# The int8 matrix is fetched once, its rounding goes to GpSimd, and mask steps and the end are rearranged

### What does this kernel compute?

```python
xn = layernorm(x)                                       # x: 96 x 1024
x = x + gnn(xn) + mix(xn)
#   gnn: q = xn wq, k = xn wk, v = xn wv; then a second projection of each (wiq, wik, wiv);
#        softmax(q2 k2^T / 8 + mask), 16 heads of 64; times v2, times wo
#        mask: 96 x 96, scattered from 3072 edges and four edge weights
#   mix: linear attention on a layernorm of xn (1024 x 3072 qkv, out_w), a layernorm, a gelu layer of 128
lhs = layernorm(x)
lhs_scale = max(abs(lhs), rows) / 127
rhs_scale = max(abs(rhs), columns) / 127                # rhs: 1024 x 1024
q_lhs = clip(round(lhs / lhs_scale), -127, 127)
q_rhs = clip(round(rhs / rhs_scale), -127, 127)
x = x + (q_lhs @ q_rhs) * lhs_scale * rhs_scale
```

### What does the change do?

The fetch with columns on partitions and the tensor of scales in memory are gone. A chunk of rhs is now laid out with the eight row blocks innermost. For each of the four chunks VectorE takes the maximum over the row blocks in a partition, GpSimd reduces it over the partitions (partition_all_reduce, 128 x 256), VectorE makes scale and inverse, one chunk is multiplied on VectorE and three on GpSimd, ScalarE adds the rounding constant, and GpSimd subtracts it, turns the layout and clips. GpSimd also adds the biases, which were added by accumulating DMAs. The ring has six slots, a parts buffer is shared. The mask steps of VectorE move from behind the edge sums to behind the third LayerNorm, and scale and low-weight steps are put in other places of its queue. At the end the rounding of one half goes to ScalarE, clips of that half go to the eviction, the last quarter is done in two parts of 128 columns, and one store goes out on another queue.

```diff
-RING = 5
+RING = 6
...
+FFN_PARTS = ((6, 0, 0, QUARTER), (7, 1, 0, QUARTER), (2, 2, 0, QUARTER), (3, 3, 0, P), (0, 3, P, P))
...
-TAIL_WARM = 24
+TAIL_WARM = 20
...
+                if c == 9:
+                    load_rhs(0)
+                if c == 11:
+                    load_rhs(1)
+            for c in range(3):
                 cs = slice(c * QUARTER, (c + 1) * QUARTER)
-                if c < 2:
-                    sp.wait_ge(ev("out_ready_pool"), c + 1)
-                else:
-                    sp.wait_ge(ev("out_ready"), c - 1)
+                sp.wait_ge(ev("out_ready_pool"), c + 1)
                 sp.dma_start(out[:, cs], x1_rows[:, cs]).then_inc(ev("out_stored"), 16)
...
+            def max_partitions(c):
+                pool.wait_ge(ev("rhs_pmax"), c + 1)
+                t = ramax[:, c % 2, :]
+                pool.partition_all_reduce(t, t, P, bass.bass_isa.ReduceOp.max).then_inc(ev("rhs_amax"), 1)
+            def scale_rhs(c):
+                pool.wait_ge(ev("rhs_inv"), c + 1)
+                st = rhs_stage[:, c % 2, :].rearrange("p (n k) -> p n k", k=KT)
+                pool.tensor_tensor(st, st, rinv[:, c % 2, :].unsqueeze(2).to_broadcast([P, QUARTER, KT]), ALU.mult)\
+                    .then_inc(ev("rhs_scaled"), 1)
+            def round_rhs(c):
+                pool.wait_ge(ev("rhs_magic"), c + 1)
+                pool.tensor_scalar(rhs_q[:, c, :].rearrange("p (k n) -> p k n", k=KT),
+                                   rhs_stage[:, c % 2, :].rearrange("p (n k) -> p k n", k=KT), -ROUND, INT8_MAX,
+                                   ALU.add, ALU.min).then_inc(ev("rhs_rounded"), 1)
+            def clip_rhs(c):
+                pool.wait_ge(ev("rhs_rounded"), c + 1)
+                pool.tensor_scalar(rhs_q[:, c, :], rhs_q[:, c, :], -INT8_MAX, None, ALU.max).then_inc(ev("rhs_clipped"), 1)
             pool.wait_ge(ev("edge_ps"), 1)
-            pool.dma_start(rhs_stage[:, 0, :], rhs_cols[0]).then_inc(ev("rhs_full0"), 16)
+            pool.dma_start(outb_rows, row_vectors[4]).then_inc(ev("biases_loaded"), 16)
+            pool.dma_start(bo_rows, row_vectors[2]).then_inc(ev("biases_loaded"), 16)
+            max_partitions(0)
+            max_partitions(1)
+            pool.wait_ge(ev("kf_rows"), 2)
+            pool.dma_start(b2_rows, row_vectors[3]).then_inc(ev("biases_loaded"), 16)
             pool.wait_ge(ev("ln_done"), 2)
             pool.wait_ge(ev("xn_tr"), 2)
-            pool.dma_start(xn_rows[:, :], row_vectors[4], accum_op=ALU.add).then_inc(ev("xn_outb"), 16)
-            pool.wait_ge(ev("kf_rows"), 2)
-            pool.dma_start(rhs_stage[:, 1, :], rhs_cols[1]).then_inc(ev("rhs_full1"), 16)
-            pool.dma_start(base_rows[:, :], row_vectors[2], accum_op=ALU.add).then_inc(ev("base"), 16)
+            pool.wait_ge(ev("biases_loaded"), 48)
+            pool.tensor_tensor(xn_rows[:, :], xn_rows[:, :], outb_rows, ALU.add).then_inc(ev("xn_outb"), 1)
+            scale_rhs(1)
+            pool.tensor_tensor(base_rows[:, :], base_rows[:, :], bo_rows, ALU.add).then_inc(ev("base"), 1)
             pool.wait_ge(ev("mk_feat"), 1)
             pool.memset(kv_ext, 0.0).then_inc(ev("kv_zero"), 1)
+            for c in range(2):
+                pool.wait_ge(ev("base" if c else "xn_outb"), 1)
+                round_rhs(c)
+                pool.wait_ge(ev("rhs_rounded"), c + 1)
+                pool.dma_start(rhs_stage[:, c, :], rhs[c + 2]).then_inc(ev(f"rhs_full{c + 2}"), 16)
+            pool.tensor_tensor(base_rows[:, :], base_rows[:, :], b2_rows, ALU.add).then_inc(ev("base"), 1)
+            clip_rhs(0)
+            clip_rhs(1)
+            max_partitions(2)
+            max_partitions(3)
+            scale_rhs(2)
+            scale_rhs(3)
+            pool.wait_ge(ev("y1_rows"), 2)
+            pool.wait_ge(ev("base"), 2)
+            pool.tensor_tensor(base_rows[:, :], base_rows[:, :], y1_rows[:, :], ALU.add).then_inc(ev("base"), 1)
+            pool.wait_ge(ev("base"), 2)
             for c in range(2, 4):
-                pool.wait_ge(ev("rhs_amax"), c - 1)
-                pool.dma_start(rhs_stage[:, c % 2, :], rhs_cols[c]).then_inc(ev(f"rhs_full{c % 2}"), 16)
-            for c in range(2):
-                pool.wait_ge(ev("rhs_amax"), c + 3)
-                pool.dma_start(rhs_stage[:, c, :], rhs[c]).then_inc(ev(f"rhs_full{c}"), 16)
-            pool.wait_ge(ev("base"), 16)
-            pool.dma_start(base_rows[:, :], row_vectors[3], accum_op=ALU.add).then_inc(ev("base"), 16)
-            pool.wait_ge(ev("rhs_rounded"), 1)
-            pool.dma_start(rhs_stage[:, 0, :], rhs[2]).then_inc(ev("rhs_full0"), 16)
-            pool.wait_ge(ev("y1_rows"), 2)
-            pool.wait_ge(ev("base"), 32)
-            pool.dma_start(base_rows[:, :], y1_rows[:, :], accum_op=ALU.add).then_inc(ev("base"), 16)
-            pool.wait_ge(ev("rhs_rounded"), 2)
-            pool.dma_start(rhs_stage[:, 1, :], rhs[3]).then_inc(ev("rhs_full1"), 16)
-            for c in range(2):
+                round_rhs(c)
+                clip_rhs(c)
...
-            def round_rhs(c):
+            def lift_rhs(c):
                 act.wait_ge(ev("rhs_scaled"), c + 1)
                 st = rhs_stage[:, c % 2, :]
                 A.activation(st, st, ACT.Copy, bias=ROUND).then_inc(ev("rhs_magic"), 1)
-                act.wait_ge(ev("rhs_magic"), c + 1)
-                A.activation(rhs_q[:, c, :], st, ACT.Copy, bias=-ROUND).then_inc(ev("rhs_rounded"), 1)
...
-            high_weights(8, 10)
+            high_weights(8, 9)
+            lift_rhs(0)
+            high_weights(9, 10)
             act.wait_ge(ev("chunk_done"), chunk_count("mq", 1))
             add_bias((0, 1), 0, mqT, "mqb", "mqT")
...
+            high_weights(14, 16)
             act.wait_ge(ev("mq_neg"), 1)
             A.activation(expT[:, :, :], negT[:, :, :], ACT.Exp).then_inc(ev("mq_exp"), 1)
-            high_weights(14, 16)
+            lift_rhs(1)
...
-            round_rhs(0)
+            high_weights(22, 24)
             deviation(2)
             A.activation(warm[:, 3:4], eps[:, :], ACT.Exp).then_inc(ev("warm"), 1)
-            round_rhs(1)
             act.wait_ge(ev("chunk_done"), chunk_count("k2", 1))
             add_bias((0, 1), 0, k2T, "bik", "k2T")
-            round_rhs(2)
+            lift_rhs(2)
             act.wait_ge(ev("chunk_done"), chunk_count("k2", 3))
             add_bias((0, 1), 1, k2T, "bik", "k2T")
-            round_rhs(3)
+            lift_rhs(3)
...
-            act.wait_ge(ev("q8_tr"), 2)
+            act.wait_ge(ev("lq"), 4)
+            A.activation(xl_rows[:, 0:HALF], xl_rows[:, 0:HALF], ACT.Copy, bias=ROUND).then_inc(ev("lq_magic_a"), 1)
+            act.wait_ge(ev("lq_magic_a"), 1)
+            A.activation(q_rows[:, 0:HALF], xl_rows[:, 0:HALF], ACT.Copy, bias=-ROUND).then_inc(ev("q_rows_a"), 1)
+            act.wait_ge(ev("q8_tr_b"), 1)
...
+                dve.wait_ge(ev(f"rhs_full{c}"), 16)
+                V.tensor_reduce(ramax[:, c % 2, :], rhs_stage[:, c % 2, :].rearrange("p (n k) -> p n k", k=KT), AX.X, ALU.max,
+                                apply_absolute_value=True).then_inc(ev("rhs_pmax"), 1)
+            def scale_columns(c):
+                dve.wait_ge(ev("rhs_amax"), c + 1)
+                sc = rscale[:, c * QUARTER:(c + 1) * QUARTER]
+                V.tensor_scalar(sc, ramax[:, c % 2, :], ABSMAX_FLOOR, 1.0 / INT8_MAX, ALU.max, ALU.mult)\
                     .then_inc(ev("rhs_scale"), 1)
-                dve.wait_ge(ev("rhs_scale"), 1)
-                V.reciprocal(rsc8[:, 1, :], rsc8[:, 0, :]).then_inc(ev("rhs_scale"), 1)
+                dve.wait_ge(ev("rhs_scale"), c + 1)
+                V.reciprocal(rinv[:, c % 2, :], sc).then_inc(ev("rhs_inv"), 1)
             def scale_rhs(c):
-                st = rhs_stage[:, c % 2, :].rearrange("p (k n) -> p k n", k=KT)
-                dve.wait_ge(ev(f"rhs_full{c % 2}"), 16 * (c // 2 + 3))
-                dve.wait_ge(ev("rinv_rows"), 16)
-                V.tensor_tensor(st, st, rinv[:, c * QUARTER:(c + 1) * QUARTER].unsqueeze(1).to_broadcast([P, KT, QUARTER]),
-                                ALU.mult).then_inc(ev("rhs_scaled"), 1)
-            def clip_rhs(c):
-                dve.wait_ge(ev("rhs_rounded"), c + 1)
-                V.tensor_scalar(rhs_q[:, c, :], rhs_q[:, c, :], INT8_MAX, -INT8_MAX, ALU.min, ALU.max)\
-                    .then_inc(ev("rhs_clipped"), 1)
-            for r in range(3):
-                duplicates(r)
+                st = rhs_stage[:, c % 2, :].rearrange("p (n k) -> p n k", k=KT)
+                dve.wait_ge(ev("rhs_inv"), c + 1)
+                V.tensor_tensor(st, st, rinv[:, c % 2, :].unsqueeze(2).to_broadcast([P, QUARTER, KT]), ALU.mult)\
+                    .then_inc(ev("rhs_scaled"), 1)
...
-            low_weights(0, 8)
+            low_weights(0, 7)
+            max_rhs(0)
+            low_weights(7, 8)
+            max_rhs(1)
             dve.wait_ge(ev("edge_ps"), 1)
```

(202 more changed lines are left out.)

38 lines of the change are left out of this document (1 added, 37 removed).

### What does the profiler show before the change?

How to read it: one execution, slowest core, us unless ns; L and a number is a source line. 1 busy time by engine, 2 the same in 40 slices (tenths; PEclk the granted TensorE clock), 3 DMA queues, 4 the chain that set the end, 5 groups by cost and what they waited for, 6 DMA issues and landing times.

```text
span 197.3 us, 3314 instructions
## 1 busy us (share of the span) xinstructions
PE 178.6 (91%) x1342; PEld 161.2 (82%) x1342; DVE 137.1 (69%) x250; ACT 96.5 (49%) x170; POOL 12.3 (6%) x28
## 2 busy tenths in 40 slices
PE   7899999999999874879999869999994979999993
PEld 7798988988999762779997559999993767899663
DVE  3789637999600696976455898451957859999874
ACT  3394202892102575001518586853699949792000
POOL 3000000011200101022000002100000000000002
PEclk9999999999999999699999999999998799999999
DMA  4999999999999999999999999999978657400002
GB/s 135 362 411 416 326 368 361 389 340 422 360 366 375 367 423 423 423 337 385 303 350 300 360 390 423 329 365 423 354 277 322 231 223 236 193 0 3 0 0 80
DMA packets 10066, 59.96 MB, mean 304 GB/s; under 512 B 1762, under 2 KB 2146, under 8 KB 3394
## 3 DMA queue, kind: packets, MB, share of 16 engines
q1 hardware_dynamic: 7700, 48.08, 63.5%
q0 software_dynamic: 1600, 9.96, 15.0%
q10 hardware_dynamic: 752, 1.71, 3.0%
HBM read 58.96 MB, written 0.40 MB: 301 GB/s over the span
## 4 chain that ended last, share of the span: by engine, by line
PE 44%; DMA 27%; DVE 14%; ACT 11%; issue 4%; SPq 0%; ACTq 0%; DVEq 0%
PE bank L887 18%; DMA ring<-weights 7%; DMA rhs_stage<-rhs 5%; PE bank L903 5%; DVE w_lo L515 5%; PE bank L905 5%; PE bank L904 5%; DMA rhs_scales<-rsc 5%; DMA rhs_stage<-rhs_cols 5%; DMA rinv<-rhs_scales 4%; PE bank L1105 3%; DVE rhs_stage L616 2%; ACT kvz L430 2%; ACT w_hi L344 2%; ACT rhs_q L352 2%
## 5 line engine op out<-in xcount | busy, mean ns | idle before, releaser
L515 DVE TENSOR_TENSOR w_lo<-ring,w_hi 128x1024 fp32r<-128x1024 f32 (+2 forms) x41 | 47.0, 1192 | 17.2 <-ACT w_hi L344 17.1
L344 ACT ACTIVATE w_hi<-ring 128x1024 fp32r<-128x1024 f32 (+2 forms) x41 | 40.1, 1032 | 16.8 <-DMA ring<-weights 13.0
L887 PEld LDWEIGHTS bank<-xnT,ring 128*128 128x128 f32 x384 | 43.4, 192 | 1.8 <-issue 1.3
L887 PE MATMUL bank<-xnT,ring 128*128 128x96 f32 x384 | 44.4, 276 | 0.2 <-ACT xnT L356 0.2
L903 PE MATMUL bank<-w_hi,y_parts 128*128 128x512 f32 x48 | 20.3, 424 | 7.7 <-DVE w_lo L515 7.7
L903 PE MATMUL bank<-w_hi,v_parts 128*128 128x256 f32 (+1 forms) x48 | 16.6, 346 | 4.2 <-DVE v_parts L757 2.9
L905 PE MATMUL bank<-w_hi,y_parts 128*128 128x512 f32 x48 | 19.4, 404 | 0.0
L904 PE MATMUL bank<-w_lo,y_parts 128*128 128x512 f32 x48 | 19.3, 402 | 0.0
L903 PEld LDWEIGHTS bank<-w_hi,y_parts 128*128 128x128 f32 x48 | 9.4, 196 | 11.3 <-DVE w_lo L515 9.6
L904 PE MATMUL bank<-w_lo,v_parts 128*128 128x256 f32 (+1 forms) x48 | 15.8, 329 | 0.0
L905 PE MATMUL bank<-w_hi,v_parts 128*128 128x256 f32 (+1 forms) x48 | 15.8, 329 | 0.0
(11 more groups left out here) (189 smaller groups left out, 235.2 us busy)
## 6 DMA issues: line engine op xcount, KB each, us to landing
ring<-weights SPq DMA_DIRECT2D x44, 1024.0 KB, 9.4
rhs_stage<-rhs_cols POOLq DMA_DIRECT2D x4, 1024.0 KB, 9.6
rhs_stage<-rhs POOLq DMA_DIRECT2D x4, 1024.0 KB, 9.1
ring<-weights SPq DMA_DIRECT2D x2, 512.0 KB, 6.0
x_rows<-row_vectors POOLq DMA_DIRECT2D x2, 384.0 KB, 12.3
rinv<-rhs_scales ACTq DMA_DIRECT2D x1, 512.0 KB, 7.6
x_rows<-x_in SPq DMA_DIRECT2D x2, 192.0 KB, 2.7
rhs_stage<-row_vectors ACTq DMA_DIRECT2D x1, 384.0 KB, 8.7
```

The source lines that it names most:

```text
L344: A.activation(w_hi[:, u % PART_BUFS, cs], unit(u)[:, cs], ACT.Copy).then_inc(ev("w_high"), 1)
L515: V.tensor_tensor(w_lo[:, u % PART_BUFS, cs], unit(u)[:, cs], w_hi[:, u % PART_BUFS, cs], ALU.subtract).then_inc(ev("w_low"), 1)
L887: ins = T.matmul(tiles(banks[j // TPB])[:, j % TPB, :], slot(w, q)[:, ((j % 2) * KT + k) * P:((j % 2) * KT + k + 1) * P], src[:, k, :], st ...
```

### How long did it take before?

| | us |
|---|---|
| median of the runs (2) | 199.24 (197.92 to 200.57) |
| profiled execution: time | 199.09 |
| profiled execution: span of the trace | 197.3 |
| TensorE busy in it | 178.6 (91%) |
| VectorE busy | 137.1 (69%) |
| ScalarE busy | 96.5 (49%) |
| GpSimd busy | 12.3 (6%) |

### What was predicted before the run?

The prediction took TensorE to carry the kernel and set its end. From 199 us it took 10 us of gains and added 5 us of new TensorE waits, giving 194 us, 8 times in 10 between 187 and 203.

### What happened to the run time?

Run time went up by 14.7%.

The changed kernel takes 227.71 us (median of 11 runs), the kernel before 199.67 us (median of 10 runs on the same chip). The ratio is 1.1465, with a 95% interval of 1.1412 to 1.1517. Some executions fall into a slower state that adds a few per cent, and the ratios leave these out, so they differ a little from the quotients of the medians. The profiled execution has a span of 225.7 us against 197.3 us, 28.4 us more.

A forecast was written before the change was run, and what follows sets the result against it.

The forecast's parts named there:

- a serial link: GpSimd's scaling, rounding, clipping and four reductions share one queue with zeroing, so VectorE and TensorE wait for its results.
- charged 5 us: New TensorE waits on GpSimd's and VectorE's queues, 5 us, at some 8 us for a reduction over partitions.
- The price of the passes: On GpSimd, 2048 columns cost up to 5.7 us against 2.3 on VectorE, from a 96x256 addition of 718 ns.
- The strongest way to the other side: Reductions of 15 us or more: VectorE holds the value product's low weights over 10 us, the output product's again; 206 us.
- 10 us back: Total gain on TensorE's waits, clock and the end, out of some 16 us that could come back.
- weights that arrive earlier: 4 MB of 60 MB loads removed and a sixth ring slot let weights run ahead: 5 us back at 73 to 80.
- a lighter ScalarE: ScalarE loses one of two 1.9 us passes per chunk; exponentials and v's low part come sooner: 4 us with the clock.
- a shorter end: Split rounding and a narrower last piece at the end gain about 1 us.
- VectorE's wait for the fourth chunk: VectorE waits for the third and fourth chunk ahead of y's low part; part of the 5 us of new waits.
- The clock: TensorE stretches following or holding waits ran at 0.79 over 8 us and 0.76 over 7 us, another 1.7 us each.

### Why was the prediction wrong?

**The main cause.** The change put 58.5 us of rounding and clips and 11.2 us of multiplications on GpSimd, and while such a pass runs, many VectorE instructions don't finish. Eight mask steps of 0.26 us each took 30.6 us, TensorE waited 25.3 us for the affine step behind them, and the kernel took 227.71 us instead of 199.67. With rounding and clips back on ScalarE and VectorE, and all the rest as changed, it took 0.9893 of the time before, no difference clear of the noise; with the multiplications back too, 0.9628. With the mask steps alone put back, it still took 224.2 us in one run, and with GpSimd's late passes delayed until the mask steps were over, 223.93: the passes then held the softmax.

The Trainium skill says in SBUF — State Buffer, section "SBUF: two separate sides", that VectorE and GpSimd share a pair of ports under an exclusive lock, for VectorE instructions in a 2-port mode or with two SBUF inputs, and that the loser blocks for the whole instruction. The trace agrees for the comparisons among the mask steps, which ended within 0.1 us of the pass (149.48 against 149.42), though it does not show in which mode they ran. Where it differs the measurement decides: additions, with two inputs from SBUF, were let go earlier, at 6.47 of 8.96 us.

**The step that failed.** The prediction said that GpSimd becomes "a serial link" and charged 5 us for results that VectorE and TensorE would wait for. It asked what GpSimd delivers late, and never what GpSimd's running does to an engine that waits for none of it: that term was missing, and the runs put it at some 31 us for the rounding and the clips (1.1465 against 0.9893 of the time before). The kernel before hardly let it be seen: GpSimd was busy for 12.3 us there in all, starts of loads among them.

**The price of the passes.** From an addition of 256 columns in 718 ns the prediction bounded a multiplication of 2048 columns by 5.7 us; it took 3.75. It had no price for rounding and clip, and treated them like the rest: they took 9.28 and 5.37 us per chunk. On VectorE the clip takes 0.68 us in the kernel before, an eighth of that. The Trainium skill's GPSIMD Engine Reference, section "Engine selection", calls one-input operations there roughly line-rate. The clip has one input, so the trace does not agree, and the measurement decides.

**The strongest way to the other side** was named, at 206 us, but for the wrong reason: reductions over partitions of 15 us or more, where its own sum assumed 8. Two of them together took 2.2 us, so the 5 us charged in that sum rested on a wrong price too. The cause that came was not on the list.

**The gains were real.** The prediction counted 10 us back: weights that arrive earlier, a lighter ScalarE, a shorter end. With no pass over rhs on GpSimd the kernel took 0.9628 of the time before, 7.4 us of 199.67. That is what is left after the new waits, and with ScalarE's second pass back, so the size of the 10 us by itself is not shown. In that kernel the waits inside the value product fell from 5.1 to 2.4 us, and the one of 2.9 us for v's low part was gone. VectorE's wait for the fourth chunk holds the output product for 3.9 us (2.5 before), which was foreseen in kind. The end, from the first addition behind the last product of wo to the last addition of VectorE, went from 10.4 to 10.1 us, about a third of the 1 us that was counted.

**The clock.** That TensorE pays again after a long wait was right, and it worked against the change: in the 26 us of idling the granted clock fell to 0.56, near the lower of its two levels (1.2 against 2.4 GHz), and the first 32 matmuls of v took 6.12 us instead of 3.74.

### What carries over to other kernels?

Work moved to GpSimd is priced by its length and by what VectorE has to do meanwhile: beside a VectorE that carries the path, a GpSimd pass can cost much of its length, however short the VectorE steps are. Here eight steps of 2.1 us in all were stretched over 30.6 us of such passes. Such a cost shows in the profile as instructions of one engine that grow and end together with another engine's, not as a wait, so compare the mean time of the same instruction before and after. Moving the victim out of the way finds another one; take the pass away.

### What did the runs show that was not expected?

- The hold does not scale with the held instruction: a step on 4 elements per row went from 0.17 to 8.63 us.
- Not all VectorE steps are held to the end. Additions of two SBUF operands were let go at about 70% of a rounding or clip pass (6.47 of 8.96, 3.75 of 5.38, 6.44 of 8.93 us), while one beside a multiplication was held to its end; reductions of one operand took their usual 0.55 us inside a pass. What ends the hold early is open.
- It goes both ways: in the kernel with GpSimd's passes delayed, a clip that began 0.01 us ahead of a multiplication and a low weight on VectorE took 6.92 instead of 5.38 us. Its timeline:

```profile
169.34 6.92 POOL L308 TENSOR_SCALAR rhs_q<-rhs_q 128x2048 bf16<-128x2048 bf16 x1
...
169.35 0.56 DVE L776 TENSOR_TENSOR kvz<-kvz,rsum 96x384 f32<-96x384 f32 x1
169.82 1.21 DVE L552 TENSOR_TENSOR w_lo<-ring,w_hi 128x1024 fp32r<-128x1024 f32 x1
```

- A reduction of 128 x 256 over partitions took 1.1 us on GpSimd. ScalarE's rounding pass took 3.96 us when it reads with a step of eight elements, and 1.91 us in the kernel before, without one.
